# Value products of each attention tile issued two tiles behind its scores instead of one

## The diff under test

At a tile's V, the products are issued only if at least two tiles are waiting, so tile t issues those of tile t-2. At a group's end two tiles are left over, and both are issued there. The evacuation of a chunk's sums, and their turning, follow one tile later too. Nothing else is changed; slots of the probabilities and banks of the scores stay at three.

```diff
 P_SLOTS = 3
+V_LAG = 2
 S_BANKS = 3
...
                 elif kind == "V":
-                    if pending:
+                    if len(pending) >= V_LAG:
                         values()
...
     assert not todo and max(slots) < TILES and max(moves) < TILES
-    values()
+    while pending:
+        values()
     while turns:
```

## The computation

```python
qkv = (x @ Wqkv_w + Wqkv_b).reshape(Bb, Ll, 3, Hh, dd)
...
scores = jnp.einsum('bhid,bhjd->bhij', q, k) * scale
causal_mask = jnp.triu(jnp.full((Ll, Ll), -10000.0, dtype=scores.dtype), 1)
attn = jax.nn.softmax(scores + causal_mask, axis=-1)
y_softmax = jnp.einsum('bhij,bhjd->bhid', attn, v)
...
state = retention * state + Gamma * hebbian
y_t = jnp.einsum('bhij,bhj->bhi', W_static + state, q_t)
...
y = alpha * y_softmax + (1.0 - alpha) * y_stp
```

## Baseline

| what | value |
|---|---|
| time, median of 3 | 1895.25 us (1894.73 to 1902.63) |
| the profiled execution | 1900.53 us, span 1898.8 us |
| TensorE matmuls busy | 1688.7 us (89%) |
| VectorE busy | 1551.2 us (82%) |
| ScalarE busy | 1352.6 us (71%) |
| GpSimd busy | 1223.0 us (64%) |
| mean granted TensorE clock | 0.932 of full speed |

### Profiler output for the unedited kernel

The page is one execution under the profiler, slowest core; times in us unless marked ns, Lnnn a source line. Parts: engine busy times, 40 slices in busy tenths (PEclk is TensorE's granted clock), DMA queues, the critical chain, the costliest instruction groups (busy, mean ns, idle before and its releaser), DMA issues. The chain is left out here.

```text
span 1898.8 us, 37291 instructions
## 1 busy us (share of the span) xinstructions
PE 1688.7 (89%) x13680; PEld 603.6 (32%) x13680; DVE 1551.2 (82%) x1709; ACT 1352.6 (71%) x2819; POOL 1223.0 (64%) x1146
## 2 busy tenths in 40 slices
PE   5996699999999999999999999999999999986633
PEld 3542122223333332233333322333323233323522
DVE  4457998998888899988888998989889999802967
ACT  2551288888886888888868887888678888894311
POOL 2102497768777777687777776877777788832535
PEclk9996599999998999999989999999989999997865
DMA  4674342241221421412214213122243121104402
GB/s 137 228 242 136 81 109 80 62 99 55 70 74 56 104 81 61 103 53 69 72 60 103 82 59 96 59 70 64 67 103 91 40 90 49 52 9 137 138 11 77
DMA packets 115176, 162.88 MB, mean 86 GB/s; under 512 B 29808, under 2 KB 57648, under 8 KB 114992
## 3 DMA queue, kind: packets, MB, share of 16 engines
q1 hardware_dynamic: 112608, 158.74, 28.7%
q10 hardware_dynamic: 2384, 1.77, 0.3%
HBM read 122.00 MB, written 38.01 MB: 84 GB/s over the span
## 5 line engine op out<-in xcount | busy, mean ns | idle before, releaser
L1399 DVE TENSOR_REDUCE pmax<-PS 128x2 f32<-128x1024 f32 (+2 forms) x1120 | 1213.6, 1130 | 147.0 <-PE PS L1203 117.1
L1351 ACT ACTIVATE probs<-PS 128x512 f32<-128x512 f32 (+3 forms) x2304 | 1124.6, 572 | 263.6 <-PE PS L1239 188.7
L1239 PE MATMUL PS<-Q_st,K_st 50*128 50x512 f16 (+3 forms) x1408 | 394.2, 366 | 15.8 <-DVE y_sb L1424 4.9
L1203 PE MATMUL PS<-K_st,Q_st 48*128 48x512 f16 (+3 forms) x1408 | 342.5, 362 | 13.4 <-DVE pmax L1399 11.3
L1260 PE MATMUL PS<-probs,V_g 128*17 128x512 f32 (+3 forms) x2816 | 346.1, 564 | 9.1 <-ACT o_t L1372 4.4
L1111 POOL TENSOR_TENSOR v_exp<-v_exp,k_rows 128x512 f32<-128x512 f32 x256 | 321.3, 1284 | 31.1 <-DMA v_exp<-qkv_t 30.4
L1153 POOL TENSOR_TENSOR state<-odd,q_rows 128x514 f32<-128x514 f32 x256 | 281.7, 1132 | 6.1
L1239 PE MATMUL PS<-Q_st,K_first 50*128 50x512 f16 (+3 forms) x896 | 270.5, 381 | 14.4 <-DVE shift L1414 6.9
L1203 PE MATMUL PS<-K_first,Q_st 48*128 48x512 f16 (+1 forms) x832 | 217.9, 406 | 25.3 <-DVE pmax L1399 23.7
L1260 PE MATMUL PS<-probs,V_first 128*17 128x512 f32 (+3 forms) x1792 | 232.4, 591 | 0.0
L1142 POOL COPY carry<-odd 128x4 f32<-128x4 f32 x64 | 12.0, 187 | 329.3 <-DVE odd L1434 329.3
(11 more groups left out here) (167 smaller groups left out, 1500.2 us busy)
## 6 DMA issues: line engine op xcount, KB each, us to landing
v_exp<-qkv_t SPq DMA_DIRECT2D x256, 256.0 KB
qkv_t<-proj SPq DMA_DIRECT2D x24, 512.0 KB, 3.8
qk_parts<-parts SPq DMA_DIRECT2D x16, 512.0 KB, 5.3
Q_st<-qk_parts SPq DMA_DIRECT2D x192, 32.0 KB, 3.8
v_rows<-vaug SPq DMA_DIRECT2D x8, 544.0 KB, 6.1
xin<-x SPq DMA_DIRECT2D x8, 512.0 KB, 6.2
k_rows<-qkv_t SPq DMA_DIRECT2D x16, 256.0 KB, 3.9
q_rows<-qkv_t SPq DMA_DIRECT2D x16, 256.0 KB, 6.2
```

Of the source, the lines that this page charges most:

```text
L1203: mm = pe.matmul(PS[:, bank, 0:width], Q_st[rows, c, pair, j * P:(j + 1) * P], keys[rows, pair, blk * CH:blk * CH + width], start=True, st ...
L1239: mm = pe.matmul(PS[:, bank, 0:CH - r * P], keys[rows, pair, kt * P:(kt + 1) * P], Q_st[rows, c, pair, r * P:CH], start=True, stop=(kt < T ...
L1351: act.activation(probs[:, tile % P_SLOTS, h, 0:CH - r * P], PS[:, step[5], 0:CH - r * P], ACT.Exp, scale=SCORE_SCALE).then_inc(exp_done, 1)
L1399: dve.tensor_reduce(pmax[:, s % 2, pair * TPC + j:GH * TPC:PAIRS * TPC, blk], PS[:, bank:bank + SIDES, 0:width], AX.X, ALU.max).then_inc(m ...
```

## Timing with the edit

Run time stayed within half a per cent, down by 0.31%.

| kernel | median, lowest to highest | runs | ratio to before (95% interval) |
|---|---|---|---|
| before | 1896.13 us (1892.82 to 1902.63) | 15 | |
| two tiles behind | 1890.59 us (1883.99 to 1897.17) | 15 | 0.9969 (0.9956 to 0.9981) |

The time lies in the predicted range, and the difference is within 0.5%, as forecast. But it is 5.5 us, not 2, and it does not come from where the prediction put it. Ratios and intervals are taken over the single runs, so a ratio is not the quotient of the two medians beside it.

The account below looks back on a forecast made before the run. The prediction took VectorE's maxima to pace attention, and ScalarE to limit the last 36 tiles. Its only counted gain was about 2 us of ScalarE's waits there, all else neutral, giving 1893 us, range 1886 to 1899.

Parts of the forecast that it names:

- No value product waits in the steady stretch: Attention between 250 and 1300 us, paced by VectorE: no value product waits for its exponentials, so nothing can be won.
- In the last 36 tiles about a third of ScalarE's 7.2 us of waits is won: After 1635 us, where ScalarE is the limit: a third of its 7.2 us waiting for TensorE goes, about 2 us.
- The wait for the evacuated sums only moves: In the last 36 tiles, value products' 4.4 us wait for evacuated sums moves by a tile.
- Wide products move into the narrow tiles at a chunk's end: Outside the last 36 tiles: 0.2 us more per narrow tile, where TensorE has such gaps before the next maximum.
- The wait that lag two takes away is already covered: Steady stretch: value products starting at 709.40 us read probabilities finished by 707.62, 1.78 us earlier.
- The way to slower: At 32 chunk ends wider products delay VectorE's maxima 0.2 us in two tiles each, 13 us, giving 1908 us; chance 0.08.

## Afterwards

### Why the prediction was right in its time and wrong in its reason

The main cause: the change keeps TensorE's clock up behind the chunk of 12 tiles (tiles 120 to 131 of each group). In the kernel before, the granted clock fell to 0.50 for 6.8 us in tiles 132 to 134 of each of the first three groups. A step of value products then took 1.91 us instead of 1.05, VectorE stood idle for up to 1.88 us before its next maxima, and the time from the last exponential of tile 131 to that of tile 137 was 18.79, 18.22 and 18.05 us. With the change it is 17.40, 16.14 and 16.14. Three runs show that this is the clock and not the order. The kernel before with 48 added score products in tiles 130 to 132, its order untouched, lost the falls as well, took 15.71 us there, and was 0.24% faster in all (ratio 0.9976, 0.9962 to 0.9991). With lag two everywhere but around that chunk, the falls and the 18.2 to 18.6 us came back. With lag two from tile 120 alone, the falls were gone, it took 16.15 us, and the kernel was 5.5 us faster in all (ratio 0.9971, 0.9957 to 0.9984); the whole change, timed beside the same runs of the kernel before, was 11.8 us faster. Over all eight profiles, the nine such places with lag one and no added work all had the fall, the three with added work had none, and of the twelve with lag two one had a shorter fall.

What TensorE did ahead of the fall: in the second group it was busy 5.61 of the 6.8 us before it in the kernel before, 6.35 with the change, and 6.72 with the added products. Narrow tiles, the last three of a chunk, have scores of 384, 256 and 128 columns instead of 512, and with lag one also the narrow value products of the tile just before; with lag two the wide products of earlier tiles stand among them. The busy share alone does not tell when the clock falls: the changed kernel's next 6.8 us had 5.68 and no fall followed. No single long pause did it in the first three groups: in the 10 us ahead of the fall the two longest gaps of TensorE were at most 0.56 and 0.53 us. The Trainium skill, on its page "TensorE: Matmul & The Clock Gate", section "A second HAM failure mode: psum-queue depth-cycling" (HAM is the block that sets this clock), describes a kernel whose short idle times between groups of matmuls are frequent enough to make the clock go down and up again. This trace agrees in kind, with those gaps of about half a microsecond, though the kernel after has a gap of 0.52 us at the same place and no fall behind it.

Point by point:

- *No value product waits in the steady stretch, so nothing is to be won there.* The first half held for TensorE's products, and its weight loads, which did wait for probabilities before 1635 us, lost nothing of that wait (10.8 us before, 13.7 after, up to 1628 us). The second half is the step that failed. It looked for the gain only in waits that the change removes. Here TensorE's clock also depended on how its work was spread, and moving work without adding or removing any changed the clock: 5.4 us in the first three groups.
- *In the last 36 tiles about a third of ScalarE's 7.2 us of waits is won, 2 us.* With the wait for the last evacuation, which this sum left out, they were 7.7 us and are 7.6. The waits for scores lost 1.4 us, but with the fall of the clock in tiles 131 to 137; two kernels with lag two and a fall there still took 13.36 and 13.43 us for these tiles, against 13.54 before and 12.00 with the change. The last evacuation now waits 1.6 us instead of 0.5. So the order gave next to nothing, and the term was right neither in size nor in kind. The value products' wait for probabilities, 4.3 us, did disappear, and was mostly free because ScalarE is the limit there (19.4 of 20 us, before and after).
- *The wait for the evacuated sums only moves.* It is 4.4 us before and after.
- *Wide products move into the narrow tiles at a chunk's end, where TensorE has gaps for them.* They fitted at most chunk ends. But this was counted as neutral, when behind the chunk of 12 it is this move that kept the clock up.
- *The wait that lag two takes away is already covered: products that start at 709.40 us read probabilities finished 1.78 us earlier.* They were finished at 707.77 us, 1.63 us earlier, since ScalarE's instructions overlap; the argument stands.
- *The way to slower, 0.2 us in two tiles at each of 32 chunk ends, 13 us.* Two of the eight chunk ends show such a cost, in each of the first three groups: tiles 137 to 140 take 0.4 us more, 1.2 us in all, and tile 120 takes 0.2 us more, 0.7 us in all.

So 2 us stood in the sum where 5.5 us were measured, and the term that was missing is the clock: 5.4 us in three groups and 1.5 us in the last (which lost a short fall), less the 1.2 us given back, are 5.7 us. That this is close to the measured difference is in part luck. The same two traces also differ by 4.0 us at the three changes of groups, by falls elsewhere that come and go, and, against the change, by 2.0 us before attention starts. That the time fell into the predicted range is luck as well, as the 2 us that the forecast rested on were not won where it put them.

What stays open. Behind a change of groups the clock falls with either lag, in 23 of the 24 such places of the eight profiles, and the changed kernel is 1.2 to 1.5 us shorter there in its trace, mostly because one step of value products less runs at half clock: the last exponential of tile 2 comes 3.84 us behind that of tile 1 in the kernel before, and 2.15 to 2.43 with the change. But 0.3 to 0.5 us of it lie before the end of the new group's tile 0. With lag two at those places alone the trace showed 0.2, 1.1 and 1.0 us and the time nothing, since that kernel paid 0.86 us elsewhere in each of the first three groups. Lag two everywhere but around the chunk of 12 was still 0.2% faster (0.9979, 0.9965 to 0.9993); its trace is 3.6 us shorter between tile 137 of a group and tile 13 of the next, over the three changes, and it lacks falls elsewhere that the profile of the kernel before had, which come and go. How much of its time is which was not settled. And the change gave 0.56% in one set of runs (0.9944, 0.9926 to 0.9962) and 0.31% in another (0.9969, 0.9956 to 0.9981); the intervals overlap a little, and no run settles whether the difference is real.

### What to carry to other kernels

When work moves between stretches of the engine that looks busiest, compare how full that engine is just before each place where its granted clock falls; a change that removes no wait can win or lose there. Look at the clock before you explain an idle gap of another engine: here VectorE's gaps of up to 1.88 us were TensorE at half speed, not a missing buffer. To test it, give the engine harmless work at that place with the order untouched.

### What the runs showed of the hardware that was not expected

The time of one and the same program follows its mean granted clock. The 15 runs of the change went from 1897.17 us at 0.935 through 1890.59 at 0.940 to 1883.99 at 0.943, and 29 runs of the kernel before from 1903.61 us at 0.930 to 1889.21 at 0.939. Of these 29, 15 ran at 0.930 to 0.933 and took 1900 us or more, and 14 at 0.935 to 0.939 and took less. The profile of the kernel before is of an execution at 0.932, so whether those at the higher clock have the falls behind the chunk of 12 is not shown. A likely part of the spread is falls that come and go behind other chunk ends: the profile of the kernel before had them at tile 37 of group 0, tile 61 of group 2 and tile 17 of group 3, that of the change at tiles 62, 37 and 62 of groups 1, 3 and 3. The same page of the Trainium skill, section "Part 1: The HAM clock gate (the "warmup" mystery)", calls the slow stretch that a kernel starts with run-variable. These profiles agree in kind: here it is falls in mid-kernel that come and go.

A fall cost less time than it took from TensorE. An estimate from the granted clock: 6.83 us at 0.50 are 3.4 us of full-speed work lost. In the kernel before, with one and the same order, tiles 60 to 64 took 12.76 us in group 2, with a fall of 6.83 us, and 10.25 or 10.26 in the other groups: 2.5 us. Tiles 35 to 40 took 14.52 us in group 0, with a fall of 3.41 us, and 13.36 in groups 1 and 2: 1.2 us. Behind the chunk of 12 the change won 2.1 and 1.9 us where a fall of 6.83 us went away whole (18.22 and 18.05 to 16.14).
